# A decoder layer on eight cores: positions by a product on TensorE, an earlier weight load, a divided square and a new order

## The diff under test

The key positions come as two rows of bf16 numbers (position rounded down to a multiple of 4, and the remainder). A new step `pos` multiplies them on TensorE with a [2, 128] tile of ones into a PSUM bank, and a new step `posev` on VectorE copies the bank to SBUF, in fp32 where it was fp16. `w_v` is loaded from SyncE's queue ahead of `wide` and the context; the first half of xT is one load instead of two. `sq` becomes two steps, one half of the channels on VectorE and the other on ScalarE, and `fv` waits for each half by itself; `fr` and `tanh` become two steps of 128 columns. All four lists are new: seven PSUM evictions move from VectorE to ScalarE in total (VectorE has 6 `pev` instead of 8, 2 `xkev` instead of 3, 1 `xvev` instead of 3 and 1 `xpev` instead of 3), `sclXE` moves from GpSimd to VectorE, both `v` steps stand ahead of the first `tr`, and `xk` behind three of them.

```diff
 ORDER = {
     "pe": """
-    k 0 @01; q @23; k 1; A 0 0 @0456; A 0 1 @1237; v 1 @4; xk 0 @26; E @7; tr 0 0 3 @3; v 0 @5; tr 0 0 0 @1; A 1 0
-    @0267; trE @3; tr 0 1 3 @1; tr 0 0 2 @4; tr 0 0 1 @5; tr 0 1 1 @2; tr 0 1 0 @3; tr 0 1 2 @0; C 0 0 @4; R 0 @5; C 0
...
-    @45; xT 0 m; xT 1 m; x2T B @0; fill 0 4 @1; selB A @7; x2T T @6; sel A; fk A @23; fr A @6; fv 0 A @4; fv 1 A @5
+    k 0 @01; q @23; k 1; pos @0; A 0 0 @2456; A 0 1 @0137; E @5; v 1 @6; v 0 @3; tr 0 0 2 @2; tr 0 1 2 @1; tr 0 1 3
+    @0; xk 0 @57; tr 0 1 0 @6; A 1 1 @0134; tr 0 0 0 @2; tr 0 0 1 @5; tr 0 1 1 @7; R 0 @6; tr 0 0 3 @2; trE @0; A 1 0
...
+    xadd @67; xT 1 m; xT 0 m; x2T B @2; fill 0 4 @3; selB A @4; x2T T @5; sel A; fk A @01; fr 1 A @5; fr 0 A @6; fv 0
+    A @7; fv 1 A @5
 """,
...
     "dve": """
-    kev 0; qev 0 1; qev 0 0; qev 1 0; qev 1 1; qE 0; qE 1; amin 0 0 1; amin 0 0 3; amin 0 1 3; amin 0 1 1; amin 0 1 0;
...
+    kev 0; qev 0 1; qev 0 0; qev 1 0; qE 0; qev 1 1; posev; qE 1; amin 0 0 2; amin 0 0 3; amin 0 1 2; amin 0 1 1; amin
...
     "pool": """
-    xb T; xb B; sclE; l1p T; sclXE m; l1p B; l2p B; l2p T; l3p A
+    xb T; xb B; sclE; l1p T; l1p B; l2p B; l2p T; l3p A
 """,
 }
...
-        pos = sb("pos", [P, S], F16)
+        pos_row, ones_row, pos = sb("pos_row", [2, S], BF16), sb("ones_row", [2, P], BF16), sb("pos", [P, S])
...
-            load(xT_sb[0:96, 0, :], xT[0:96, 0:S], in_x0)
+            load(xT_sb[:, 0, :], xT[:, 0:S], in_x0)
             load(xT_sb[:, 1, :], xT[:, S:2 * S], in_x1)
             load(consts_sb[:, :], consts, in_const)
+            load(w_v[:, :, :].rearrange("p c n -> p (c n)"), wv, in_wv)
             load(wide_sb[:, :], wide, in_wide)
             load(ctx_hi[:, :], ctxhi, in_ctxhi)
...
             load(w_k[:, 0, :], wk[:, 0:D], in_wk0)
-            load(xT_sb[96:P, 0, :], xT[96:P, 0:S], in_x0)
             load(w_k[:, 1, :], wk[:, D:2 * D], in_wk1)
+            load(pos_row[:, :], posrow, in_pos)
             load(w_q[:, :, :].rearrange("p c n -> p (c n)"), wq, in_wq)
-            load(pos[:, :], posrow.rearrange("(a n) -> a n", a=1).broadcast_to([P, S]), in_pos)
             act.wait_ge(warm_ready, 2)
             act.activation(pre[:, :], warm[:, 0:1], ACT.Exp)
-            load(w_v[:, :, :].rearrange("p c n -> p (c n)"), wv, in_wv)
             load(bv_r[:, :], bv.rearrange("(a n) -> a n", a=1).broadcast_to([P, D]), in_bv)
...
+                elif kind == "sq":
+                    c, t = a
+                    act.wait_ge(*done("fk", t))
+                    act.activation(kact[:, c, :], bank(("fk", t), c)[:, 0:ALL], ACT.Relu).then_inc(relu_ready, 1)
+                    act.wait_ge(relu_ready, 1 if t == "A" else 2)
+                    act.activation(ksq[:, c, :], kact[:, c, :], ACT.Square).then_inc(*up(e))
                 elif kind == "tanh":
-                    t = a[0]
-                    act.wait_ge(*done("fr", t))
-                    act.activation(tanh[:, :], bank(("fr", t))[:, 0:D], ACT.Tanh, scale=0.5).then_inc(*up(e))
+                    h, t = a
+                    act.wait_ge(*done("fr", h, t))
+                    act.activation(tanh[:, h * P:h * P + P], bank(("fr", h, t))[:, 0:P], ACT.Tanh, scale=0.5).then_inc(*up(e))
...
+            dve.memset(ones_row[:, :], 1.0).then_inc(ones_ready, 1)
...
+                if kind == "posev":
+                    dve.wait_ge(*done("pos"))
+                    dve.tensor_copy(pos[:, :], bank(("pos",))).then_inc(*up(e))
...
                     dve.wait_ge(*done("A", u, c))
-                    dve.wait_ge(in_pos, 16)
+                    dve.wait_ge(*done("posev"))
...
                 elif kind == "sq":
-                    t = a[0]
+                    c, t = a
                     dve.wait_ge(*done("fk", t))
-                    step(dve.tensor_scalar(kact[:, :, :], neighbours(("fk", t))[:, :, 0:ALL], 0.0, None, ALU.max))
-                    dve.tensor_tensor(ksq[:, :, :], kact[:, :, :], kact[:, :, :], ALU.mult).then_inc(*up(e))
+                    step(dve.tensor_scalar(kact[:, c, :], bank(("fk", t), c)[:, 0:ALL], 0.0, None, ALU.max))
+                    dve.tensor_tensor(ksq[:, c, :], kact[:, c, :], kact[:, c, :], ALU.mult).then_inc(*up(e))
...
+                elif kind == "pos":
+                    if new(in_pos, 16):
+                        pe.wait_ge(in_pos, 16)
+                    if new(ones_ready, 1):
+                        pe.wait_ge(ones_ready, 1)
+                    pe.matmul(bank(e), ones_row[:, :], pos_row[:, :], start=True, stop=True).then_inc(*up(e))
...
                 elif kind == "fr":
-                    t = a[0]
+                    h, t = a
...
                     for c in range(CC):
-                        ins = pe.matmul(bank(e)[:, 0:D], mixed[:, 1, c, :], w_r[:, c, :], start=(c == 0), stop=(c == CC - 1))
+                        ins = pe.matmul(bank(e)[:, 0:P], mixed[:, 1, c, :], w_r[:, c, h * P:h * P + P], start=(c == 0),
+                                        stop=(c == CC - 1))
...
                 elif kind == "fv":
                     h, t = a
-                    if new(*done("sq", t)):
-                        pe.wait_ge(*done("sq", t))
-                    for c in range(CC):
+                    for c in range(CC):
+                        if new(*done("sq", c, t)):
+                            pe.wait_ge(*done("sq", c, t))
```

More of the change, by code:

```diff
@@ L7 @@
 BF16 = mybir.dt.bfloat16
-F16 = mybir.dt.float16
 I32 = mybir.dt.int32
@@ L73 @@
-    @6; xtr 1 1 0 m @4; CX 0 1 m @23; xv 0 @05; xtr 1 1 1 m @1; mean @7; CX 0 0 m; xR m @6; CX 1 1 m; CX 1 0 m; xadd
-    @45; xT 0 m; xT 1 m; x2T B @0; fill 0 4 @1; selB A @7; x2T T @6; sel A; fk A @23; fr A @6; fv 0 A @4; fv 1 A @5
+    k 0 @01; q @23; k 1; pos @0; A 0 0 @2456; A 0 1 @0137; E @5; v 1 @6; v 0 @3; tr 0 0 2 @2; tr 0 1 2 @1; tr 0 1 3
+    @0; xk 0 @57; tr 0 1 0 @6; A 1 1 @0134; tr 0 0 0 @2; tr 0 0 1 @5; tr 0 1 1 @7; R 0 @6; tr 0 0 3 @2; trE @0; A 1 0
+    @1457; C 0 0 @6; C 0 1; tr 1 1 1 @0; tr 1 1 0 @7; tr 1 0 3 @2; wo T @3; tr 1 1 2 @2; xk 1 @45; x1T m @6; tr 1 0 2
@@ L75 @@
+    @7; tr 1 0 1 @0; xq m @1; R 1 @0; tr 1 0 0 @3; X 0 m @4567; tr 1 1 3 @2; C 1 0 @3; C 1 1; XE m @2; wo B @3; xtr 0
+    1 1 m @1; X 1 m @4567; xtr 0 0 1 m @0; xtr 0 1 0 m @1; xv 1 @23; xtr 1 1 1 m @0; xtrE m @1; xtr 1 1 0 m @4; xtr 1
+    0 1 m @5; xtr 0 0 0 m @6; xR m @7; xtr 1 0 0 m @2; CX 0 1 m @01; xv 0 @34; mean @5; CX 1 1 m; CX 1 0 m; CX 0 0 m;
+    xadd @67; xT 1 m; xT 0 m; x2T B @2; fill 0 4 @3; selB A @4; x2T T @5; sel A; fk A @01; fr 1 A @5; fr 0 A @6; fv 0
+    A @7; fv 1 A @5
 """,
@@ L76 @@
     "act": """
[L77 to L81, removed]
+    kev 1; exp 0 0 2; exp 0 0 3; exp 0 1 2; csum 0; exp 0 1 3; exp 0 1 1; exp 0 1 0; exp 0 0 0; expE; pev 0 1 3; csum
@@ L82 @@
+    1; pev 0 1 2; exp 0 0 1; xkev 0 0; pev 0 1 0; pev 0 0 0; pev 0 0 1; pev 0 1 1; exp 1 1 3; exp 1 1 1; exp 1 1 0;
+    exp 1 1 2; exp 1 0 3; exp 1 0 1; exp 1 0 2; pev 1 0 3; pev 1 1 0; exp 1 0 0; xkev 1 1; x1ev m; pev 1 0 1; pev 1 1
+    3; xexp 0 1 m; xexp 0 0 m; xexpE m; xpev 0 1 1 m; xpev 0 0 1 m; xpev 0 1 0 m; xexp 1 0 m; xexp 1 1 m; xvev 1 0;
+    xvev 1 1; xpev 1 1 1 m; xpev 1 0 1 m; xpev 0 0 0 m; xpev 1 0 0 m; xvev 0 0; sq 1 A; tanh 1 A; tanh 0 A
 """,
     "dve": """
-    kev 0; qev 0 1; qev 0 0; qev 1 0; qev 1 1; qE 0; qE 1; amin 0 0 1; amin 0 0 3; amin 0 1 3; amin 0 1 1; amin 0 1 0;
@@ L85 @@
[L85 to L89, removed]
@@ L90 @@
-    mulX 0 m; mulX 1 m; l2n B; l2s T 0; l2s T 1; l2b T; sc T; x2ev B; scl T; mixr B; mixk B; x2ev T; mixk T 0; mixk T
-    1; mixr T; sq A; gate 0 A; gate 1 A; l3b A; l3n A
+    kev 0; qev 0 1; qev 0 0; qev 1 0; qE 0; qev 1 1; posev; qE 1; amin 0 0 2; amin 0 0 3; amin 0 1 2; amin 0 1 1; amin
+    0 1 3; amin 0 1 0; vev 1; amin 0 0 0; dmT; aminE; vev 0; count; amin 0 0 1; rcpE; pev 0 0 2; xkev 0 1; tab 0; amin
+    1 1 0; amin 1 1 3; amin 1 1 1; Rev 0; pev 0 0 3; evE; amin 1 1 2; amin 1 0 3; amin 1 0 1; amin 1 0 2; mul 0; pev 1
@@ L92 @@
+    1 1; amin 1 0 0; l1a T; pev 1 1 2; l1b T; tab 1; l1n T; xkev 1 0; pev 1 0 2; xqev m; qxE m; Rev 1; pev 1 0 0; xmax
+    0 1 m; xmax 0 0 m; mul 1; xmaxE m; l1a B; l1b B; rcpXE m; sclXE m; xmax 1 0 m; l1n B; xmax 1 1 m; xtab m; xevE m;
+    xpev 1 1 0 m; xRev m; xvev 0 1; l2a B; l2b B; mulX 1 m; mulX 0 m; l2n B; l2s T 1; l2s T 0; l2b T; sc T; x2ev B;
+    scl T; mixk B; mixr B; x2ev T; mixk T 0; mixk T 1; mixr T; sq 0 A; gate 0 A; gate 1 A; l3b A; l3n A
 """,
     "pool": """
-    xb T; xb B; sclE; l1p T; sclXE m; l1p B; l2p B; l2p T; l3p A
+    xb T; xb B; sclE; l1p T; l1p B; l2p B; l2p T; l3p A
@@ L124, in rare_orders @@
     pool += [("l2p", "R"), ("l3p", "R")]
-    pe += [("x2T", "R"), ("selB", "R"), ("sel", "R"), ("fk", "R"), ("fr", "R"), ("fv", 0, "R"), ("fv", 1, "R")]
-    dve += [("x2ev", "R"), ("mixk", "R"), ("mixr", "R"), ("sq", "R"), ("gate", 0, "R"), ("gate", 1, "R"), ("l3b", "R"), ("l3n", "R")]
-    act += [("tanh", "R"), ("store", "R")]
```

(30 more changed lines are left out.)

3 lines of the change are left out of this document (removed).

## The computation

```python
def layer(x, ctx, pad_mask):              # x (2,512,256), ctx (2,1024,192), 16 heads of 16
    Q, K, V = x @ Wq + bq, x @ Wk + bk, x @ Wv + bv
    scores = Q @ K.T * 0.25 + slope[head] * (k_pos - q_pos)          # per head
    x = layernorm(x + softmax(scores) @ V @ Wo + bo)
    q, k, v = x @ Wxq.T, *(ctx @ Wkv.T)                              # cross attention
    x = layernorm(x + softmax(where(pad_mask, q @ k.T * 0.25, -1e9)) @ v)
    x_prev = shift_rows(x)
    xr, xk = mu_r * x + (1 - mu_r) * x_prev, mu_k * x + (1 - mu_k) * x_prev
    out = sigmoid(xr @ W_r.T) * (square(relu(xk @ W_k.T)) @ W_v.T)
    return layernorm(x + out)
```

## Baseline

| | |
|---|---|
| median of 3 runs | 80.69 us (80.36 to 82.37) |
| the profiled execution's own time | 81.29 us |
| its span, slowest core (core 5) | 79.5 us |
| spans of the 8 cores | 75.1 to 79.5 us |
| mean granted TensorE clock, core 5 | 0.973 |
| TensorE busy, core 5 | 68.2 us (86%) |
| VectorE busy | 50.2 us (63%) |
| ScalarE busy | 30.6 us (38%) |
| GpSimd busy | 6.5 us (8%) |
| largest pieces of the chain of waits | TensorE 57%, DMA 16% (all of it the load of w_v) |

### Profiler output for the unedited kernel

The page is one execution under the profiler, slowest core; times in us unless marked ns, Lnnn a source line. Parts: engine busy times, 40 slices in busy tenths (PEclk is TensorE's granted clock), DMA queues, the critical chain, the costliest instruction groups (busy, mean ns, idle before and its releaser), DMA issues.

```text
span 79.5 us, 1607 instructions; the slowest of 8 cores (75.1 to 79.5 us)
## 1 busy us (share of the span) xinstructions
PE 68.2 (86%) x607; PEld 42.7 (54%) x607; DVE 50.2 (63%) x144; ACT 30.6 (38%) x68; POOL 6.5 (8%) x19
## 2 busy tenths in 40 slices
PE   2996998079999999999999999998999999989000
PEld 1332451076318598733799752826986797677000
DVE  2000091799009899889699526999992587954820
ACT  0420012399657677729616000685980300001000
POOL 2002000000520300000200000003002020200020
PEclk9999999985899999999999999999999999999997
DMA  0789999987910000000000000000000000000001
GB/s 0 147 250 296 133 103 214 317 246 206 380 51 23 27 10 4 0 0 8 0 0 0 0 0 0 8 0 0 0 0 0 0 8 0 4 8 0 0 8 66
DMA packets 3205, 5.01 MB, mean 63 GB/s; under 512 B 632, under 2 KB 1788, under 8 KB 3196
## 3 DMA queue, kind: packets, MB, share of 16 engines
q1 hardware_dynamic: 1996, 3.24, 14.7%
q10 hardware_dynamic: 1200, 1.64, 9.0%
HBM read 4.75 MB, written 0.13 MB: 61 GB/s over the span
## 4 chain that ended last, share of the span: by engine, by line
PE 57%; DMA 16%; issue 10%; DVE 6%; ACTq 3%; ACT 2%; POOL 1%; POOLq 1%; DVEq 0%
DMA w_v<-in_wv 16%; PE ps L824 15%; PE ps L893 6%; PE ps L903 6%; PE ps L833 5%; PE ps L919 5%; DVE xnmax L720 3%; ACTq L415 3%; PE ps L951 3%; PE ps L926 3%; PE ps L909 3%; PE ps L1054 2%; PE ps L1014 2%; ACT probs L475 2%; PE ps L961 1%
## 5 line engine op out<-in xcount | busy, mean ns | idle before, releaser
L455 ACT ACTIVATE probs<-probs,nmax 128x512 f32<-128x512 f32 x16 | 11.4, 712 | 6.5 <-DVE nmax L578 6.4
L578 DVE CUSTOM_DVE_ANT_0 probs<-ps,pos,consts_sb 128x512 f32<-128x512 f32 x16 | 11.2, 747 | 2.6 <-DMA pos<-in_posrow 2.1
L824 PE MATMUL ps<-wide_sb,probs 128*128 128x128 f32 x96 | 12.4, 277 | 0.3 <-ACT probs L475 0.3
L824 PEld LDWEIGHTS ps<-wide_sb,probs 128*128 128x128 f32 x96 | 10.5, 141 | 3.5 <-issue 2.8
L475 ACT ACTIVATE probs<-ps,xnmax 128x1024 f32<-128x1024 f32 x4 | 4.5, 1114 | 7.3 <-DVE xnmax L720 7.3
L893 PE MATMUL ps<-w_v,xT_sb 128*128 128x256 f32 x16 | 4.7, 450 | 2.7 <-DMA w_v<-in_wv 2.7
L841 PE MATMUL ps<-warm 128*128 128x512 bf16 x11 | 4.9, 632 | 1.5 <-DVE warm L529 1.5
L536 DVE TENSOR_SCALAR kT<-ps,consts_sb 128x512 f32<-128x512 f32 x1 | 0.8, 751 | 8.5 <-PE ps L856 8.5
L893 PEld LDWEIGHTS ps<-w_v,xT_sb 128*128 128x128 f32 x16 | 3.3, 218 | 3.9 <-DVE nmax L578 3.5
L625 DVE COPY pt<-ps 128x512 f32<-128x512 f32 x8 | 5.2, 683 | 0.3
L720 DVE TENSOR_REDUCE xnmax<-ps 128x1 f32<-128x1024 f32 x4 | 4.8, 1216 | 0.6 <-PE ps L1054 0.6
(11 more groups left out here) (158 smaller groups left out, 102.5 us busy)
## 6 DMA issues: line engine op xcount, KB each, us to landing
w_ffn<-in_wffn SPq DMA_DIRECT2D x1, 768.0 KB, 6.0
ctx_hi<-in_ctxhi SPq DMA_DIRECT2D x1, 512.0 KB, 11.4
w_k<-in_wk ACTq DMA_DIRECT2D x2, 128.0 KB, 5.3
xT_sb<-in_xT SPq DMA_DIRECT2D x1, 256.0 KB, 6.0
w_q<-in_wq ACTq DMA_DIRECT2D x1, 256.0 KB, 6.8
ctx_lo<-in_ctxlo SPq DMA_DIRECT2D x1, 256.0 KB, 13.0
w_v<-in_wv ACTq DMA_DIRECT2D x1, 256.0 KB, 13.0
w_kvhi<-in_wkvhi ACTq DMA_DIRECT2D x1, 256.0 KB, 12.4
```

Source lines behind the costliest of these rows:

```text
L455: act.activation(probs[:, u, c, r, :], probs[:, u, c, r, :], ACT.Exp, bias=nmax[:, n:n + 1], scale=-1.0, accum_out=sums[:, n:n + 1]).then_ ...
L578: dve.tensor_tensor_reduce(out=probs[:, u, c, r, :], in0=bank(("A", u, c), r), in1=pos[:, :], scale=const["nslope"][:, 4 * c + r:4 * c + r ...
L824: ins = pe.transpose(b_[:, i * rows:i * rows + rows], src[:, i * P:i * P + P], ident[0:rows, 0:rows])
```

## Timing with the edit

Run time went down by 3.9%.

The kernel takes 77.56 us (median of 4 runs, 77.28 to 77.73) where the kernel before takes 80.61 us in the same comparison (4 runs, 80.36 to 82.37): 3.05 us less, a ratio of 0.961 with a 95% interval of 0.957 to 0.966. It is faster. Ratios with an interval, and the column "undisturbed" of a later table, leave out runs in which one die was slower than the other at a lower clock and runs over 1.5% above the fastest of their kernel.

The account below looks back on a forecast made before the run. TensorE, busy 86% of the span, was taken as the bound. Terms -2.66 (w_v gap) + 0.44 (position product) - 0.1 (square) = -2.3 us took 80.69 to 78.4 us, range 76.9 to 80.3 us.

Parts of the forecast that it names:

- The gap for w_v goes: minus 2.66 us: Between scores and v product on TensorE: loading w_v ahead of the context removes the 2.66 us idle wait.
- w_v would be there by 12 us: Front loads: w_v, moved ahead of the context, whose first part landed at about 14 us, arrives by 12 us.
- The product costs 0.44 us, VectorE starts its minima at 12.9 us: Front: position product adds 0.44 us on TensorE; VectorE pays a 0.68 us eviction, starts minima at about 12.9, not 14.32 us.
- Seven evictions keep TensorE fed but shorten nothing: Moving about 4.8 us of evictions from VectorE to ScalarE, busy only 38%, gains no time while TensorE is full.
- The divided square is worth 0.1 us, halving the gate's product costs as much: Last stage, before fv: halving the square gains 0.1 us at most; halving fr costs about as much.
- The way to the other side: ScalarE's added evictions between exponentials release transposes and banks later, some tenths of a us at six or seven places: 81.0 us.

## Looking back

### Why the prediction was right, and where not

The prediction was 78.4 us in a range of 76.9 to 80.3 us; the time is 77.56 us. Direction and range held; the gain was 3.05 us where 2.3 us was forecast, and the sum behind it had two terms missing. As these had opposite signs, that it came out so near is in part luck.

**The main cause.** TensorE has a long unbroken stretch, 52.4 us from the end of the first scores to the last stage, and everything that makes it stand ahead of or inside that stretch adds to the time of that core. Before the change most cores had such a stand somewhere, for w_v, the positions, w_kvhi, w_q or xT, of very different length: the stretch took 52.7 to 56.8 us by core, after it 52.4 or 52.5 us on seven of eight cores. The time is the slowest core's. The cause is the three edits of the loads: w_v early, the positions by a product instead of the broadcast load, and xT's first half in one load. With these alone, in the old order, the kernel took 79.0 us where the kernel before took 81.56 and the whole change 78.06 us on the same chip: 2.56 of 3.50 us (over the undisturbed runs alone 2.51 of 2.55 us).

**"The gap for w_v goes: minus 2.66 us."** Right for the change as a whole: the v product on core 5 waits for nothing now. But the gap had two owners. With w_v early as the only edit, the v product still stood up to 1.7 us for the first minimum, whose positions came late, so the earlier w_v alone does not give 2.66 us. That w_v would be there by 12 us held: issued at 2.14 us, it took 7.8 us, and it had landed by 9.9 us on every core.

**What was missing: the clock.** The prediction counted a gap as its length. On core 5 the stretch went from 56.80 to 52.37 us, 4.43 us for a gap of 2.66 us; the other 1.74 us (56.80 - 52.4 - 2.66) is the time at half clock behind the gap, and the clock rows of the kernel before give 1.70 us of it: the granted clock was 0.81, 0.50 and 0.84 in the windows of 2 us from 16 to 22 us. With w_q issued later, so that TensorE stood 3.6 us for it on core 0, and the q product starting at the same instant, the span of core 0 was 79.7 us with an empty stand and 77.9 us with twelve unneeded products in it: the idle gap cost 1.8 us beyond its own length.

**What was missing: the wait that takes the place of the first.** On core 5 w_q landed at about 10.1 us instead of 8.9 us (issue 2.11 us plus 6.8 us), and TensorE stood 1.24 us for it. Why it came later on this core is not shown: it was issued 0.18 us later and w_v now stood ahead of it on the other queue, but over the eight cores the median landing did not move (9.2 us before, 9.1 us after), and with w_v early as the only edit it was 9.45 us. The two omissions had opposite signs, so the sum looked better than its terms: on core 5, from the start of the k product, 0.90 us earlier, 2.00 us more up to the end of the scores (1.24 us of it the wait, 0.3 us the position product, 0.3 us the scores themselves), 4.43 us less in the long stretch, 0.26 us less at the end, together 3.59 us.

**One edit got no term at all.** xT's first half in one load was not in the prediction's sum. Undone alone, it left the kernel at 79.73 us beside 80.64 us for the kernel before, which cannot be told from no difference (ratio 0.999, 0.985 to 1.012), so most of the gain seems to hang on it; the whole change was not run on that chip. It lets w_q go out at 2.25 us instead of 2.7 us, ahead of which the new load of the position row had been put. With the position product as the only edit, all cores waited 1.2 to 3.6 us for w_q. The edits are not additive: each removes one stand, and the time shows it only when no other core has another one.

**"The product costs 0.44 us, VectorE starts its minima at 12.9 us."** The product ran 0.39 us and moved the scores by 0.31 us. The 0.44 us was read off warm-up products, which ran at half pace: the same product took 0.23 us (2.75 us for twelve) where it filled the stand for w_q. The minima started at 13.61 us, 0.7 us later than forecast, as w_q's wait held the scores back; their own wait fell from 2.10 to 0.27 us.

**"Seven evictions keep TensorE fed but shorten nothing."** Right: the stretch takes 52.41 us with the old order and 52.37 us with the new one, once the loads are equal. With the loads of before, the new order does shorten it, from 54.50 to 52.70 us, although w_v landed no earlier: the edge scores stand ahead of the v product and fill 1.05 us of the stand, the scores end 0.7 us later, and the longest wait left for w_v was 0.7 us (one profiled run of each kernel). That kernel took 80.53 us against 83.02 us, with a ratio of 0.984 and an interval of 0.947 to 1.021, so whether the new order alone makes the kernel faster is open. It and the early w_v work on the same stand, and so their gains do not add up.

**"The divided square is worth 0.1 us, halving the gate's product costs as much."** The size failed. The last stage, from fk to the last normalisation, went from 6.31 to 6.05 us (within 0.01 us on every core), and nearly all of that lies ahead of fv: the gate's product as eight pieces of 128 columns is followed by fv 0.89 us after its start, where four of 256 columns and the wait for the square took 1.13 us. What the prediction had wrong is the overlap: it took the end of the gate's product, 72.44 us, as the earliest start of fv, but on TensorE one product starts about 0.16 us ahead of the end that the profile gives the last one (the gate's product at 71.41 us, fk's end at 71.57 us). So fv could have started at about 72.28 us, and the square held it 0.26 us, not 0.1 us; this is an estimate from the rows. The two were not tried apart.

**The way to the other side**, some tenths lost at six or seven places by ScalarE's fuller list, to 81.0 us, did not come: TensorE lists no wait for ScalarE over 0.3 us, and had that one before.

**What stays open.** Why the same load lands 1 to 4 us apart on different cores of one run, and why a w_q issued 0.9 us later came 6.7 to 7.2 us late on half of the cores, no run tells. Nor is it known why the six first products of one core ran at half pace behind a stand of only 1.1 us.

### What to carry to other kernels

When the metric is the slowest of several cores, look at the waits of every core before predicting: the stand that sets the time may be another one on each, and removing one only shows once the next is short as well. Price an idle gap of TensorE of some us as its length plus the time that the low clock behind it costs (here mostly 1.7 to 1.8 us, on some cores about twice that), read the pace of the products as well as the clock row, and after moving a load forward ask which load it was put ahead of.

### What the runs showed of the hardware

- In the profiled runs, all 20 stands of TensorE of 2.3 to 7.2 us between its first product and the v product had a stretch at the low clock (0.50) that began inside or behind them; of five between 2.0 and 2.2 us one had it (2.0 us, for xT, in the kernel with the new order and the old loads), and the clock rows show none on a core with shorter ones. But on one such core (a stand of 1.1 us right behind the warm-up) six products took 4.48 us instead of 2.74 us.
- What was missing from a granted clock of 1.00, summed over rows of 1 us, was 1.70 or 1.71 us on 13 of the 21 cores that show a low clock there, 3.41 or 3.42 us on seven and 5.12 us on one (stand of 7.1 us). On the long stands a part of it fell inside the stand, where it costs nothing.
- The granted clock is given as 1.00 from the first products on, but the eleven warm-up products took up to 4.88 us, 0.44 us each, and the same product 0.23 us (2.75 us for twelve) behind the first half of k. In the first microseconds the pace of the products says more than the clock row.
- A load issued 0.45 us later, with 64 KB more ahead of it on its queue, landed about 1.5 us later: w_q at 9.7 to 11.5 us in the kernel with w_v early and the positions by the product, at 8.5 to 9.8 us with xT's first half in one load as well (two chips). The Trainium skill, "DMA: Bandwidth & Descriptors", section "Issuing engines are not separate DMA queues", says that loads of all issuing engines run on the same 16 DMA engines and interleave. The traces agree: on one chip the context's first part, on SyncE's queue with the same loads ahead of it and the same issue time (2.57 us), landed at 12.6 us (median of the cores) where ScalarE's queue carried the position broadcast, and at 10.3 us where it carried the short position rows instead.
